# Paired variance statistics of interleaved tiles, with the maximum and the exponential placed earlier, in a fused convolution and expert kernel

**Trace summary.** The page is one execution under the profiler, slowest core; times in us unless marked ns, Lnnn a source line. Parts: engine busy times, 40 slices in busy tenths (PEclk is TensorE's granted clock), DMA queues, the critical chain, the costliest instruction groups (busy, mean ns, idle before and its releaser), DMA issues.

```text
span 2831.5 us, 57118 instructions
## 1 busy us (share of the span) xinstructions
PE 2163.5 (76%) x16934; PEld 1849.6 (65%) x16934; DVE 2211.8 (78%) x8402; ACT 1627.4 (57%) x4712; POOL 1621.2 (57%) x5244
## 2 busy tenths in 40 slices
PE   7998988989899898998989989865544445544544
PEld 6887777877777787877777778754324445444444
DVE  6999999999999999999999999985433445534442
ACT  6887777777777777777777778732211122211222
POOL 5776777777777777777777777787211121112210
PEclk9999999999999999999999999997676777767678
DMA  4444444444444444444444444443749999999999
GB/s 158 164 150 142 156 138 163 145 154 148 149 159 142 150 150 149 151 151 155 154 150 150 149 153 146 153 149 127 263 155 397 402 409 407 411 413 405 396 404 409
DMA packets 212038, 614.36 MB, mean 217 GB/s; under 512 B 18704, under 2 KB 21072, under 8 KB 178832
## 3 DMA queue, kind: packets, MB, share of 16 engines
q1 hardware_dynamic: 186128, 459.68, 45.9%
q10 hardware_dynamic: 17408, 134.22, 11.5%
q0 software_dynamic: 8192, 16.79, 2.0%
HBM read 324.31 MB, written 286.33 MB: 216 GB/s over the span
## 4 chain that ended last, share of the span: by engine, by line
DVE 58%; DMA 20%; PE 8%; POOL 7%; issue 5%; SPq 1%; ACT 1%; DVEq 0%; POOLq 0%; ACTq 0%
DVE Y L650 17%; DVE st L657 13%; DVE st L642 11%; DMA Y<-row_scratch 7%; DVE cidx L674 6%; DMA out_dram<-Y 5%; DVE cand L672 5%; DMA tok_scratch<-Y,RU_all 4%; DMA tok_scratch<-G,RU_all 2%; POOL F L423 2%; PE bank L890 1%; PE bank L1024 1%; PE bank L921 1%; PE bank L1041 1%; PE bank L937 1%
## 5 line engine op out<-in xcount | busy, mean ns | idle before, releaser
L423 POOL TENSOR_SCALAR F<-Y,pr 128x128 f32<-128x128 f32 x2048 | 717.4, 370 | 26.6 <-POOL pr L416 0.5
L650 DVE SCALAR_TENSOR_TENSOR Y<-bank,pr,Y 128x128 f32<-128x128 f32 x2048 | 571.3, 342 | 57.2 <-PE bank L890 37.0
L519 ACT ACTIVATE F<-Y,pr 128x128 f32<-128x128 f32 x1984 | 607.7, 389 | 4.6 <-POOL pr L416 4.6
L1041 PE MATMUL bank<-ident,X 128*128 128x128 f32 x2048 | 297.6, 315 | 328.2 <-DVE Y L871 120.9
L890 PE MATMUL bank<-BT,X 128*128 128x128 f32 x4096 | 511.1, 277 | 11.7 <-DVE Y L650 10.6
L921 PE MATMUL bank<-F 128*128 128x128 f32 x4096 | 502.3, 276 | 7.8 <-ACT F L519 7.6
L1041 PEld LDWEIGHTS bank<-ident,X 128*128 128x128 f32 x2048 | 281.5, 166 | 344.1 <-DVE Y L871 124.2
L890 PEld LDWEIGHTS bank<-BT,X 128*128 128x128 f32 x4096 | 484.3, 193 | 16.6 <-DVE Y L650 16.2
L921 PEld LDWEIGHTS bank<-F 128*128 128x128 f32 x4096 | 478.1, 192 | 14.1 <-ACT F L519 11.3
L609 ACT ACTIVATE Y<-bank 128x512 f32<-128x512 f32 x256 | 141.5, 599 | 592.1 <-PE bank L1041 383.9
L657 DVE BATCH_NORM_STATS2 st<-Y 128x6 f32<-128x128 f32 x2048 | 443.2, 280 | 9.3
(11 more groups left out here) (133 smaller groups left out, 2332.6 us busy)
## 6 DMA issues: line engine op xcount, KB each, us to landing
X<-in_x_dram SPq DMA_DIRECT2D x256, 512.0 KB, 4.0
tok_scratch<-Y SPq DMA_DIRECT2D x256, 512.0 KB, 2.8
X<-tok_scratch SPq DMA_DIRECT2D x64, 2048.0 KB, 17.9
out_dram<-Y ACTq DMA_DIRECT2D x64, 2048.0 KB, 13.4
X<-in_L_ffn_weight_dram SPq DMA_DIRECT2D x20, 1024.0 KB, 8.6
kept_scratch<-G SPq DMA_DIRECT2D x16, 512.0 KB, 3.9
Y<-in_L_ffn_weight_dram SPq DMA_DIRECT2D x8, 1024.0 KB, 11.5
Y<-kept_scratch SPq DMA_DIRECT2D x10, 512.0 KB, 27.8
```

The costliest lines, as they stand in the source:

```text
L423: ins = pool.tensor_scalar(z2[:, (2 * a + h) % 3, i % 4, :], Y[:, a % RY, i, :], pr[:, a % RP, 8 + i:9 + i], 1.0, ALU.mult, ALU.mult)
L519: ins = act.activation(zT[:, w % 2, 4 * h + i, :], Y[:, w % RY, 4 * h + i, :], ACT.Copy, scale=pr[:, t % RP, 4 * h + i:4 * h + i + 1])
L650: ins = dve.scalar_tensor_tensor(tile, bank[h][:, (i % 4) * 128:(i % 4 + 1) * 128], pr[:, (a - 18) % RP, i:i + 1], tile, ALU.mult, ALU.add)
L1041: ins = pe.transpose(bank[m % TB][:, i * 128:(i + 1) * 128], xin[n % NW][:, q // 4, (q % 4) * 4 + i, :], ident[:, :])
```

**Timings so far.**

| what | value |
|---|---|
| median of 3 runs | 2836.01 us (2829.41 to 2838.95) |
| profiled execution, its own time | 2833.31 us |
| its span | 2831.5 us |
| VectorE (DVE) busy | 2211.8 us, 78% |
| TensorE (PE) busy | 2163.5 us, 76% |
| ScalarE (ACT) busy | 1627.4 us, 57% |
| GpSimd (POOL) busy | 1621.2 us, 57% |
| DMA | 614.36 MB, mean 217 GB/s |
| chain that ended last, by engine | DVE 58%, DMA 20%, PE 8%, POOL 7% |
| mean granted TensorE clock | 0.904 |

**Task.**

```python
# x: (16, 128, 128, 128), one image is C=128 channels by N=16384 positions
def _ln_c(v, eps=1e-6): ...            # mean and variance over the channels
x = x + _L0_conv_ref(_ln_c(x), L0_conv_w)      # gram = z z^T / N; y = gram z; w y
t = _to_tokens(x)                              # (16, 16384, 128)
t = t + _L0_ffn_ref(_ln_t(t), gate_w, gate_b, weight1, weight2)
# _ln_t: mean and variance over the 128 channels of each token, eps 1e-5
# _L0_ffn_ref: logits over 64 experts, softmax over the 16384 tokens, the top 8 tokens
#   of each expert are gathered, pooled, sent through two matrices with a gelu,
#   weighted and added back to their tokens
x = _from_tokens(t, x)
```

**Change tried.** One `bn_stats` now reads two tiles as an interleaved stream of 256 elements, so that the instruction's even half belongs to one tile and its odd half to the other; `variance` reads a finished mean and sum of squares per tile where it combined two halves before. This applies to both kinds of chunk statistics and to those of the gathered rows. `best` moves ahead of the tokens of the chunk's second half on VectorE (except in the first chunk of an image, where it stays first), and on ScalarE `softmax_part` moves ahead of the copy of the second half's transposes.

```diff
-        st = sb("st", [128, 2, 24, 6])
-        wk = sb("wk", [128, 4, 24])
+        st = sb("st", [128, 2, 12, 6])
+        wk = sb("wk", [128, 3, 24])
...
             def variance(t):
                 w, s = chain_width(t), t % 3
-                src = st[:, t % 2, 0:w, :]
-                diff, both, sq, part = (wk[:, i, 0:w] for i in range(4))
+                src = st[:, t % 2, 0:w // 2, :].rearrange("p i (e f) -> p (i e) f", e=2)
                 pool.wait_ge(st_ready, CH[t])
-                pool.tensor_tensor(diff, src[:, :, 1], src[:, :, 4], ALU.subtract)
                 if w == 24:
-                    pool.tensor_tensor(tg[:, :], src[:, 16:24, 1], src[:, 16:24, 4], ALU.add)
-                settle(pool.tensor_tensor(both, src[:, :, 2], src[:, :, 5], ALU.add))
-                pool.tensor_tensor(sq, diff, diff, ALU.mult)
-                pool.tensor_scalar(wk[:, 3, 0:8], wk[:, 1, 0:8], 4.0 / C, 4.0e-6, ALU.mult, ALU.add)
-                settle(pool.tensor_scalar(wk[:, 3, 8:w], wk[:, 1, 8:w], 4.0 / C, 4.0e-5, ALU.mult, ALU.add))
-                pool.tensor_tensor(vv[:, s, 0:w], sq, part, ALU.add).then_inc(v_ready, 1)
+                    pool.tensor_scalar(tg[:, :], src[:, 16:24, 1], -1.0, 1.0, ALU.mult, ALU.mult)
+                pool.tensor_scalar(vv[:, s, 0:8], src[:, 0:8, 2], 4.0 / C, 4.0e-6, ALU.mult, ALU.add)
+                pool.tensor_scalar(vv[:, s, 8:w], src[:, 8:w, 2], 4.0 / C, 4.0e-5, ALU.mult, ALU.add).then_inc(v_ready, 1)
...
+                if not border and has_after(t - 3):
+                    softmax_part(t - 3)
                 if u < NCH:
                     copy_xT(u, 1)
-                if has_after(t - 3):
+                if border and has_after(t - 3):
                     softmax_part(t - 3)
...
             def stats_x(u, t):
-                for i in range(8):
-                    ins = dve.bn_stats(st[:, t % 2, i, :], Y[:, u % RY, i, :])
+                for i in range(0, 8, 2):
+                    ins = dve.bn_stats(st[:, t % 2, i // 2, :], Y[:, u % RY, i:i + 2, :].rearrange("p i c -> p c i"))
...
             def stats_x2(a, h):
-                for i in range(4 * h, 4 * h + 4):
-                    ins = dve.bn_stats(st[:, a % 2, 8 + i, :], Y[:, a % RY, i, :])
+                for i in range(4 * h, 4 * h + 4, 2):
+                    ins = dve.bn_stats(st[:, a % 2, 4 + i // 2, :], Y[:, a % RY, i:i + 2, :].rearrange("p i c -> p c i"))
...
-                dve.scalar_tensor_tensor(wsum[:, :], tg[:, :], -0.5, rw[:, :], ALU.mult, ALU.mult, accum_out=wt[:, 0:1]
+                dve.scalar_tensor_tensor(wsum[:, :], tg[:, :], 1.0, rw[:, :], ALU.mult, ALU.mult, accum_out=wt[:, 0:1]
...
                     ins = stats_x2(t, 0)
-                    tokens(t, 1)
                 if not late and has_after(t - 3):
                     best(t - 3)
+                if has_after(t):
+                    tokens(t, 1)
...
-                            ins = dve.bn_stats(st[:, t % 2, 16 + k, :], G[:, k, :])
+                            ins = dve.bn_stats(st[:, t % 2, 8 + k // 2, :], G[:, k:k + 2, :].rearrange("p k c -> p c k"))
```

More of the change, by code:

```diff
@@ L756, in _ @@
                     if t == taken_at(b):
-                        for k in range(K):
-                            if b == B - 1 and k % 2 == 0:
+                        for k in range(0, K, 2):
+                            if b == B - 1:
                                 dve.wait_ge(last_gathered[k // 2], 32)
```

**Estimate beforehand.** VectorE bounds the main loop, 7.22 us of work in a 7.49 us step; pairing frees 0.60, TensorE's 6.75 then limits, so 0.44 arrives (step 7.05), times 256 chunks about 110 us: 2726 us, range 2665 to 2795.

**After the run.** New time over old: 0.9523, so faster.

The changed kernel takes 2699.49 us (median of four runs, 2697.46 to 2702.39) against 2835.88 before: ratio 0.9523, 95% interval 0.9504 to 0.9542, a gain of 136 us. The profiled execution took 2700.55 us with a span of 2698.7 us, so 132.8 us of span are to be found.

A forecast was written before the change was run, and what follows sets the result against it.

The forecast's parts named there:

- VectorE as the limit of the main loop: Main loop, 400 to 1800 us: VectorE bounds the 7.49 us step with 7.22 us of work, TensorE close behind with 6.75.
- The price of a pair: Paired statistics on VectorE: about 0.345 us each, eight 2.76 us against 3.36 for sixteen single ones, freeing 0.60 a step.
- The binding engine changes: Main loop: VectorE's work falls to 6.6 us a step, below TensorE's 6.75, so TensorE becomes the limit.
- TensorE taking back part of the gain: Main loop: with the two engines near each other and exchanging banks, only 0.44 us of the freed 0.60 a step arrives.
- the 7.05: Main loop: the predicted new step in us, 0.44 us less than before.
- GpSimd's shorter variance: GpSimd's variance: off VectorE's sum, mainly helping TensorE's logits, which wait for the previous exponential; no time credited.
- The forecast of 110 us: Whole kernel: 0.44 us less a step, times 256 chunks, gains about 110 us.
- The earlier maximum and exponential: The two moves: off VectorE's sum, mainly helping TensorE's logits, which wait for the previous exponential; no time credited.
- The way to the other side: Interleaved reads cost 0.70 ns an element more: pair 0.52 us, VectorE's step 0.8 longer, kernel about 3045; chance of slower 0.16.

**Why the prediction came out as it did.**

**The measured cause.** The change gained 136 us (2835.9 to 2699.5), and the pairing alone, with both moves undone, gains 125 (2833.4 to 2708.2 us). The pairing works through two engines. With all the rest as changed and only GpSimd's variance put back to its old length the kernel takes 2751.5 us, so the shorter variance is worth 52 us there (40 with unpaired statistics, 2824.6 to 2784.9). The remainder of the pairing is VectorE's shorter statistics, 73 to 85 us: 2824.6 to 2751.5 us with the long variance, 2784.9 to 2699.5 with the short one. The two moves give 9 us. These runs come from sets whose kernels before differ by up to 4 us.

**VectorE as the limit of the main loop: right before the change, and for the larger part of each image after it.** VectorE's five largest lines held 83% of the chain of waits from 900 to 1700 us before and 49% after. VectorE's work a chunk fell from 7.21 to 6.74 us (its busy share of 800 us times the step), and the step fell as much, from 7.46 to 7.01 us.

**The price of a pair**, 0.345 us, was a little low. The instruction's duration rose as expected, by 141 ns for 128 more elements (280 to 421), 1.10 ns an element. But the busy share rose by 0.15 to 0.16 us, to 0.355 and 0.379, since less of a pair's duration is shared with its neighbour. Statistics freed 0.42 us a chunk, not 0.60. The Trainium skill ("Vector Engine (DVE) Microarchitecture Reference", section 5.2) has 1.0417 ns a column plus about 75 ns an instruction after overlap; by that a pair would take 342 ns (an estimate from that page), and the trace shows 355 and 379.

**"The binding engine changes", with TensorE taking back part of the gain: half right.** It changes for about a third of each image: in one image VectorE is busy 61.1 of 62.5 us and TensorE 58.8, and in the 38.1 us behind them TensorE 38.0 and VectorE 35.4. But TensorE took back almost nothing, and that term of the sum failed: VectorE's work fell by 0.47 us and the step by 0.45, where a quarter of the gain, 0.16 us, was written off. With a quarter of the statistics' elements left out, 0.55 us a chunk off VectorE (four instructions at 0.0685 and four at 0.068), the step fell by a further 0.29 us to 6.72, and only then was TensorE full all the time, 398.5 us of 400. TensorE's busy time a step, 6.75 us before, was a good floor; the 7.05 that the prediction set above it for lack of slack between the engines was not needed. That the step came out near 7.05 all the same is two errors that cancel, which is luck: 0.47 us came off VectorE where 0.60 was expected, and nearly all of it was kept where a quarter was written off.

**GpSimd's shorter variance, priced at nothing because it is off VectorE's sum and would mainly help TensorE's logits: this step failed most.** GpSimd was busy 76% in the main loop, which looks like slack, but it also waits in every chunk for the seed from ScalarE. In the ramp (from the start to the first `tokens`) this ring of GpSimd and ScalarE alone set the pace, 3.47 us a turn, and in the last 18 chunks (behind the last `stats_x`) GpSimd with its scaling and gathers did. With paired statistics and the old variance the ramp lasted 74.3 us and the last 18 chunks 137.1, as in the kernel before (74.8 and 137.2); with the short variance and unpaired statistics they lasted 64.4 and 124.7, as in the changed kernel (64.0 and 123.8). So these 24 us are the variance's alone, whatever VectorE does. In the main part between them the variance decided how much of VectorE's gain arrived: 1757.4 us before, 1672.6 with paired statistics and the old variance, 1650.1 with the short one. With the old variance GpSimd hardly waited for statistics there (1.3 us in 800), and ScalarE waited 123.6 us for the variance where it waits 10.8 in the changed kernel. By which wait this lengthens the step is not settled, as none of VectorE's listed waits there is for GpSimd. The forecast of 110 us had nothing for the ramp and counted the last 18 of its 256 chunks like steady ones; the main part's 238 chunks measured 107 us, near the 105 that 0.44 us each would make, and the 26 us above the forecast are mostly the ramp and the last chunks.

The Trainium skill ("Perfetto Trace Analysis", section "Identifying the Most-Contended Engine") takes the busy share of VectorE, ScalarE and GpSimd to find the bottleneck, and says in the next section, "Optimization Strategy", that a kernel can have regimes in which it changes. The regimes are here. The share misleads in the ramp: from 10 to 60 us before, GpSimd was busy 31.05 us of 50, the least of the four engines, and yet the chain of waits ran through it and ScalarE.

**The earlier maximum and exponential** did free TensorE's logits, as the prediction said: with the moves alone that wait fell from 68.6 us in 800 to 7.4. But a wait of 53.1 us for VectorE at the convolution took its place, and the kernel gained 9 us.

**The way to the other side**, a surcharge of 0.70 ns an element on interleaved reads, which would have made the kernel slower, did not come: reading the same two tiles straight shortened the instruction by 6 to 7 ns in 256 elements. The surcharge had been read from an addition with a permuted write (1042 against 685 ns) and did not carry over to a one-input read from two alternating places.

**What to carry to other kernels.**

Price every engine's round trip in each stage, not its busy share: an engine that waits each round for another's answer has a ring of its own, and shortening it by a few small instructions was worth about a third of the gain here, about half of that in the ramp and the last chunks. Where one engine is made faster, add up the next engines' rounds with their waits, stage by stage, since the engine that sets the step can change within one image. And a wait removed from an engine that runs ahead of the limit comes back at its next hand-over.

**What the runs showed of the hardware.**

- One `bn_stats` over two tiles, alternating between places 512 bytes apart, takes 418 to 421 ns for 256 elements; straight it takes 412 to 414. The Trainium skill ("Vector Engine (DVE) Microarchitecture Reference", section 5.2) reports the full read rate for a one-source operation whose single read stream alternates at every element between two regions 16 KiB apart. The trace, with 512 bytes, agrees to within 2%.
- GpSimd's small instructions of the variance and the root, on 8 or 16 columns, take 0.20 to 0.25 us in the main loop (means by group) and in the ramp start 0.20 to 0.38 us apart where they do not wait for ScalarE. There, two of them in place of six made the ring only 0.61 us shorter, because part of what was saved turned into a longer wait for ScalarE (0.57 to 1.19 us).
